# Down product of the expert layer taken one step later, in another bank, and the first norm earlier in the step

## What was changed

- The down product of a batch (`down_half`, 2 x 12 matmuls) leaves the second half of its step. It is done one step later (for batch i-3), in the bank PO, which PV of batch i-1 wrote and the turn on VectorE has read: one half after the first chunk of scores, the other after `max_chunk` 5. Its eviction, addition and store go one step later too, and X2 gets a third buffer. Batch 12, whose down product is now not done in the last step, gets it in the tail.
- `gate_up(1)` stands before `project_qk` on TensorE, and the second row mask before the turns of PV on VectorE. ScalarE evicts the gate and up products before Q and K.
- On VectorE the gating of the hidden rows stands before the first maximum; the two hidden masks stand later.
- The first norm of batch i+3: GpSimd takes its root at the start of the step, after the row masks of batch i-2; ScalarE scales it after the second exponential instead of after the tenth.

```diff
-        X2 = [sb(f"X2{p}", [P, NT, D], F32) for p in range(2)]
+        X2 = [sb(f"X2{p}", [P, NT, D], F32) for p in range(3)]
         def down_bank(bt, t):
-            return (MX[0], BC)[t] if ends(bt) else MX[1] if bt.b == NB - 2 else BB
+            return (MX[0], BC)[t] if ends(bt) else MX[1] if bt.b == NB - 2 else BB if bt.b == NB - 3 else PO
...
             def pv(bt, half):
                 if half == 0:
                     pe.wait_ge(s_v, bt.count(1, 1))
                     pe.wait_ge(s_exp, bt.count(NCH, NCH))
+                    if (due := bt.by(-3).count(1, 1)) is not None:
+                        pe.wait_ge(s_yc, due)
             def down_half(bt, t):
                 if t == 0:
                     pe.wait_ge(s_hm, bt.count(2, 2))
+                    pe.wait_ge(s_ot, bt.by(2).count(2, 1))
             def logits(bt):
                 elif (due := bt.by(-1).count(1, 1)) is not None and not ends(bt):
-                    pe.wait_ge(s_yc, due)
+                    pe.wait_ge(s_ht, due)
# TensorE, a step
                 gate_up(m2, 0)
+                gate_up(m2, 1)
                 project_qk(i2)
-                gate_up(m2, 1)
                 max_chunk(i1, 0)
                 max_chunk(i1, 1)
                 score_chunk(i0, 0)
+                down_half(m3, 0)
                 score_chunk(i0, 1)
                 max_chunk(i1, 2)
                 project_out(m1)
...
                 max_chunk(i1, 5)
+                down_half(m3, 1)
                 score_chunk(i0, 5)
...
                 score_chunk(i0, 8)
-                down_half(m2, 0)
                 max_chunk(i1, 9)
-                down_half(m2, 1)
                 x2_turn(m1)
# TensorE, the tail
             score_chunk(xl, 2)
+            down_half(xc, 0)
             project_out(xp)
+            down_half(xc, 1)
# ScalarE, a step
                 hidden_masks(m2)
-                qk(i2)
                 gates_scale(m2)
                 gate_tanh(m2)
+                qk(i2)
                 exps(i0, 0)
                 exps(i0, 1)
+                norm1(i3)
                 exps(i0, 2)
...
                 exps(i0, 8)
+                result(m3)
                 turned_x2(m1)
-                result(m2)
                 exps(i0, 9)
-                norm1(i3)
                 exps(i0, 10)
# ScalarE, the tail
             for n in range(3, 6):
                 exps(xl, n)
+            result(xc)
# VectorE, a step
                 rows_mask(m2, 0)
+                rows_mask(m2, 1)
                 out_turn(m1, 0)
                 out_turn(m1, 1)
-                rows_mask(m2, 1)
                 out_norm(m1)
                 out_scale(m1)
                 out_back(m1)
-                maxima(i1, 0)
                 hidden_gate(m2)
                 hidden_product(m2)
+                maxima(i1, 0)
                 maxima(i1, 1)
...
                 maxima(i1, 5)
+                maxima(i1, 6)
+                maxima(i1, 7)
                 hidden_mask_first(m2)
-                maxima(i1, 6)
-                hidden_mask_second(m2)
-                maxima(i1, 7)
                 maxima(i1, 8)
                 maxima(i1, 9)
+                hidden_mask_second(m2)
                 maxima(i1, 10)
# GpSimd, a step
+                if (due := m2.count(2, 2)) is not None:
+                    pool.wait_ge(s_xm, due)
+                rstd1(i3)
                 attention(m1)
                 hidden(m2)
                 qk(i2)
                 rstd2(m1)
                 rows2(m1)
-                rstd1(i3)
                 rows1(i3)
-                result(m2)
                 residual(i0)
+                result(m3)
```

More of the change, by code:

```diff
@@ L307, in run @@
                 step_all(i // 2, i % 2)
-        xd, xp, xl = [Batch(0, NB - k) for k in (3, 2, 1)]
+        xc, xd, xp, xl = [Batch(0, NB - k) for k in (4, 3, 2, 1)]
         def ends(bt):
@@ L471, in step_all @@
                 load_m(cur, (2, 3))
-                late = Batch(trip, u - 3)
+                late = Batch(trip, u - 4)
                 if late.there():
@@ L516, in _ @@
             load_m(xl, (2, 3))
-            store(Batch(0, NB - 4))
+            store(Batch(0, NB - 5))
+            store(xc)
             store(xd)
@@ L913, in step_all @@
             def step_all(trip, u):
-                i2, i1, i0, m1, m2 = [Batch(trip, u + k) for k in (2, 1, 0, -1, -2)]
+                i2, i1, i0, m1, m2, m3 = [Batch(trip, u + k) for k in (2, 1, 0, -1, -2, -3)]
                 score_chunk(m1, 14)
@@ L1260, in norm2 @@
                 for t in range(NT):
-                    copy(X2F[:, t, :], X2[bt.par][:, t, :], ACT.Identity, scale=RS2[:, t, :],
+                    copy(X2F[:, t, :], X2[bt.b % 3][:, t, :], ACT.Identity, scale=RS2[:, t, :],
                          bias=NM2[:, t, :]).then_inc(s_x2f, 1)
@@ L1330, in result @@
                     act.wait_ge(s_y[prev.par], due)
-                copy(Y[bt.par][:, :, :], BB[:, 0:NT * D].rearrange("p (t d) -> p t d", t=NT),
+                copy(Y[bt.par][:, :, :], PO[:, 0:NT * D].rearrange("p (t d) -> p t d", t=NT),
                      ACT.Copy).then_inc(s_yc, 1)
@@ L1367, in step_all @@
             def step_all(trip, u):
-                i3, i2, i1, i0, m1, m2 = [Batch(trip, u + k) for k in (3, 2, 1, 0, -1, -2)]
+                i3, i2, i1, i0, m1, m2, m3 = [Batch(trip, u + k) for k in (3, 2, 1, 0, -1, -2, -3)]
                 exps(m1, 14)
@@ L1584, in norm2 @@
                 apart(dve, bt)
-                normalise(bt, X2[bt.par], MV2, RS2, X2F, s_x2f)
+                normalise(bt, X2[bt.b % 3], MV2, RS2, X2F, s_x2f)
             def gates_scale(bt):
@@ L1646, in result_last @@
                     dve.wait_ge(s_y[xl.par], xl.by(-2).half(16, 16))
-                v.tensor_tensor(Y[xl.par][:, t, :], down_bank(xl, t)[:, D * t:D * t + D], X2[xl.par][:, t, :],
+                v.tensor_tensor(Y[xl.par][:, t, :], down_bank(xl, t)[:, D * t:D * t + D], X2[xl.b % 3][:, t, :],
                                 ALU.add).then_inc(s_yf, 1)
@@ L1793, in attended @@
                 dve.wait_ge(s_xbb, bt.count(1, 1))
-                if (due := bt.by(-2).count(1, 1)) is not None:
+                if (due := bt.by(-3).count(1, 1)) is not None:
                     dve.wait_ge(s_yf, due)
-                v.tensor_tensor(X2[bt.par][:, :, :], wo_bank(bt)[:, 0:NT * D].rearrange("p (t d) -> p t d", t=NT),
+                v.tensor_tensor(X2[bt.b % 3][:, :, :], wo_bank(bt)[:, 0:NT * D].rearrange("p (t d) -> p t d", t=NT),
                                 XBB[:, :, :], ALU.add).then_inc(s_x2, 1)
@@ L1805, in ln2_stats @@
                 for t in range(NT):
-                    v.bn_stats(ST2[:, t, :], X2[bt.par][:, t, :]).then_inc(s_ln2, 1)
+                    v.bn_stats(ST2[:, t, :], X2[bt.b % 3][:, t, :]).then_inc(s_ln2, 1)
             def ln2_aggregate(bt):
@@ L1826, in result @@
                 v.tensor_tensor(Y[bt.par][:, :, :], down_bank(bt, 0)[:, 0:NT * D].rearrange("p (t d) -> p t d", t=NT),
-                                X2[bt.par][:, :, :], ALU.add).then_inc(s_yf, 1)
+                                X2[bt.b % 3][:, :, :], ALU.add).then_inc(s_yf, 1)
             def logits_max(bt):
@@ L1998, in _ @@
             maxima(x2, 6)
+            maxima(x2, 7)
             norm2(x0)
-            maxima(x2, 7)
             maxima(x2, 8)
@@ L2155, in result @@
                 apart(pool, bt)
-                g.tensor_tensor(Y[bt.par][:, :, :], Y[bt.par][:, :, :], X2[bt.par][:, :, :],
+                g.tensor_tensor(Y[bt.par][:, :, :], Y[bt.par][:, :, :], X2[bt.b % 3][:, :, :],
                                 ALU.add).then_inc(s_yf, 1)
```

## The program it belongs to

```python
# attention, on layernorm(x): 16 heads of 8 channels
attn = jnp.einsum('bhld,bhrd->bhlr', q, k) * scale
dist = jnp.clip(arange(L)[None, :] - arange(L)[:, None], -64, 8) + 64
rel = jnp.einsum('bhld,lrd->bhlr', q, dist_emb[dist]) * scale
out = softmax(attn + rel) @ v          # per head
x = x + out @ Wo.T + bo
# experts, on layernorm(x): 8 experts, the best one only
logits = x @ gate_w.T
sel, rw = argmax(logits), sigmoid(max(logits))
for e in range(8):
    xs = x * (rw * (sel == e))[:, None]
    out = out + (xs @ w_up[e].T) * silu(xs @ w_gate[e].T) @ w_down[e].T
x = x + out
```

## Baseline

| | before |
|---|---|
| time, median of 3 runs | 438.04 us (436.5 to 438.79) |
| profiled execution: time, span of the core | 438.03 us, 436.1 us |
| granted TensorE clock, mean | 0.992 |
| busy: PE / PEld / DVE / ACT / POOL | 92% / 81% / 81% / 67% / 42% |
| chain that ended last: PE / DVE / ACT / issue | 55% / 24% / 10% / 8% |

### One profiled run, no edit

One profiled execution on the slowest core, in us unless ns is written; L12 is line 12 of the kernel. 1 busy time (PEld: TensorE's weight loads), 2 busy tenths in 40 slices (PEclk: granted clock), 3 DMA queues, 4 the chain that ended last, 5 costly groups with the idle time before them and its releaser, 6 DMA issues.

```text
span 436.1 us, 18770 instructions
## 1 busy us (share of the span) xinstructions
PE 403.1 (92%) x7827; PEld 352.3 (81%) x7827; DVE 353.8 (81%) x901; ACT 293.7 (67%) x607; POOL 184.5 (42%) x320
## 2 busy tenths in 40 slices
PE   8898887999999999999999999999999999999846
PEld 3797677898989888888989898888889898888625
DVE  4888467788898897888898997978888888878775
ACT  7555647686878778686868786886868686657221
POOL 4669425171726455361717254452717161411010
PEclk9999899999999999999999999999999999999998
DMA  8411847758492929376594929284675739000000
GB/s 252 133 27 40 235 62 232 114 178 167 142 203 76 233 58 259 70 221 127 164 182 137 206 70 239 55 250 85 209 126 188 147 130 207 12 4 14 8 8 26
DMA packets 84277, 57.77 MB, mean 132 GB/s; under 512 B 7776, under 2 KB 76256, under 8 KB 84064
## 3 DMA queue, kind: packets, MB, share of 16 engines
q1 hardware_dynamic: 82848, 56.51, 51.4%
q10 hardware_dynamic: 1344, 0.06, 0.3%
HBM read 31.31 MB, written 24.77 MB: 129 GB/s over the span
## 4 chain that ended last, share of the span: by engine, by line
PE 55%; DVE 24%; ACT 10%; issue 8%; POOL 2%; DMA 1%; DVEq 0%; ACTq 0%; POOLq 0%
DVE MXR L1742 12%; PE PO L700 7%; PE MX L560 6%; PE BC L700 6%; PE MX L566 5%; PE SC L560 5%; ACT PT L1118 5%; PE BA L538 4%; PE BA L540 3%; PE BA L539 3%; PE SC L566 3%; ACT XNF L1250 2%; DVE HM L1775 2%; PE BB L538 1%; DVE ST L1806 1%
## 5 line engine op out<-in xcount | busy, mean ns | idle before, releaser
L1742 DVE TRANSPOSE_TENSOR_REDUCE MXR<-MX 128x16 f32<-128x512 f32 x256 | 176.8, 704 | 44.9 <-PE MX L566 42.2
L1118 ACT ACTIVATE PT<-SC 128x512 f32<-128x512 f32 x248 | 140.1, 597 | 36.7 <-PE SC L566 31.3
L560 PE MATMUL MX<-Z,K 128*128 128x128 f16 (+1 forms) x1056 | 102.7, 217 | 11.3 <-DVE MXR L1742 7.6
L560 PE MATMUL SC<-Z,K 128*128 128x128 f16 x992 | 95.9, 216 | 2.5 <-ACT PT L1118 1.3
L560 PEld LDWEIGHTS MX<-Z,K 128*128 128x128 f16 x1056 | 64.6, 97 | 20.7 <-DVE MXR L1742 17.0
L566 PE MATMUL MX<-R,TZ 128*128 128x64 f16 x1354 | 69.5, 192 | 0.0
L560 PEld LDWEIGHTS SC<-Z,K 128*128 128x128 f16 x992 | 62.7, 97 | 5.5 <-ACT PT L1118 5.4
L566 PE MATMUL SC<-R,TZ 128*128 128x64 f16 x1270 | 65.1, 192 | 0.0
L2090 POOL TENSOR_SCALAR OC<-OC 128x256 f16<-128x256 f32 x14 | 5.7, 404 | 124.2 <-DVE OC L1725 124.2
L566 PEld LDWEIGHTS MX<-R,TZ 128*128 128x128 f16 x1354 | 56.6, 97 | 0.0
L566 PEld LDWEIGHTS SC<-R,TZ 128*128 128x128 f16 x1270 | 53.1, 97 | 0.0
(11 more groups left out here) (288 smaller groups left out, 869.5 us busy)
## 6 DMA issues: line engine op xcount, KB each, us to landing
turned_q<-QA SPq DMA_DIRECT2D x28, 512.0 KB, 4.3
R<-turned_q SPq DMA_DIRECT2D x56, 256.0 KB, 5.6
K<-wide_k SPq DMA_DIRECT2D x14, 384.0 KB, 6.6
flat_q<-QK SPq DMA_DIRECT2D x28, 128.0 KB, 2.0
Z<-flat_q SPq DMA_DIRECT2D x56, 64.0 KB, 3.6
wide_k<-QK SPq DMA_DIRECT2D x14, 192.0 KB, 2.0
XF<-in_x SPq DMA_DIRECT2D x16, 128.0 KB, 4.2
XB<-in_x SPq DMA_DIRECT2D x16, 128.0 KB, 3.7
```

What stands on the lines that cost most here:

```text
L560: last = mm(o[:, :, split:QR], keys_of, moving[:, :, split:QR], start=g == 0 and not split, stop=g == NG - 1 and not groups, skip_group_ch ...
L1118: copy(PT[:, rt, :, QR * lb:QR * lb + QR], score_bank(bt, n)[:, :].rearrange("p (h l) -> p h l", h=NH), ACT.Exp, scale=SCALE).then_inc(s_e ...
L1742: v.tensor_reduce(MXR[:, rt, :].rearrange("p (j g b) -> p g j b", j=4, b=8)[:, :, :, lb], MX[n % 2][:, :].rearrange("p (h l) -> p h l", l= ...
```

## Timing with the edit

The edit cost 1.4% of the run time.

| | before | after |
|---|---|---|
| time, median | 437.50 us (4 runs) | 443.17 us (4 runs, 442.14 to 445.41) |
| ratio to before, 95% interval | | 1.0135 (1.0086 to 1.0183) |
| span of the profiled execution | 436.1 us | 441.4 us |
| granted TensorE clock, mean | 0.992 | 0.996 |
| one step in the middle (start of PV to start of the next PV) | 24.04 us | 24.43 us |

The kernel became slower by 1.35%. By the last rows, the 5.30 us that the span grew are -0.76 us ahead of the steps' first PV, +4.78 us in the steps, and +1.28 us in the tail. The down product of batch 12 is the one that moved from the steps to the tail.

A forecast was written before the change was run, and what follows sets the result against it. TensorE was taken to bound the steps, but not alone, with VectorE and ScalarE making it wait. Thirteen steps at 0.5 us won give 6.5 us, less some 0.5 us for the tail: 438 - 6 = 432 us, range 427 to 437.5 us.

The forecast's parts named there:

- strongest way to the other side: Early down product delays output projection, second norm and its turn by up to half its length; 0.3 us a step lost, 442 us; slower: 0.10.
- 0.5 to 0.6 us a step are won: TensorE's holes in each of thirteen steps: 0.3 us for the mask goes, and about 0.3 of the other 1.3 us.
- The hidden gate goes into VectorE's idle time: VectorE, before its first maximum: the change puts the hidden gate into the 0.93 us that VectorE idles there.
- The first norm delays early exponentials: ScalarE: the first norm, 0.88 us, leaves the late exponentials and delays early ones, so part of the waiting only moves.
- GpSimd's earlier root lies in idle time: GpSimd, in each step: the first norm's root, taken earlier, falls in idle time; no size given.
- the second row mask frees 0.3 us: TensorE's wait for the second row mask: the mask comes before it is wanted, freeing 0.3 us a step.
- The tail costs 0.5 us: Tail, after the thirteen steps: one more down product and eviction there cost some 0.5 us.

## Afterwards

### Why the prediction was wrong

The prediction was 432 us, with 427 to 437.5 us as its range; measured was 443.17 us against 437.5 us, 1.35% slower. As its strongest way to the other side, with a tenth of the chances, it named the effect that decided, a later turn of the second norm, and 442 us for it. It led it over the output projection, though, and that is not the path that the runs show.

Times below are counted from the start of PV, the product that opens a step. The turn of the second norm is a transposition on TensorE; it needs the scaling of that norm by ScalarE and then its split by GpSimd.

**The main cause.** The down product (24 matmuls, 1.3 us) was moved from just ahead of the turn of the second norm to the early part of the step. Its second half now stands right ahead of the chunk of scores 5. That chunk starts 1.26 us later, by ScalarE's order the scaling of the second norm 0.71 us later, and its split ends 0.66 us later. In both kernels the turn starts 0.06 us behind the end of the split, so it comes 0.66 us later as well; behind it 0.27 us are won back (0.21 us with the down product alone moved), and a step takes 24.43 us instead of 24.04 us. And as the work that had stood ahead of the turn is gone, what TensorE wins ahead of it turns into waiting, 1.32 us a step. With the down product moved and the other orders of a step as before, the kernel took 442.8 us, 1.1% above before. With the changed kernel's scaling of the second norm one place sooner on ScalarE it took 439.7 us, and the wait at the turn fell from 1.32 to 0.85 us. With the second half alone put back ahead of the turn (and the hidden masks, which would wait for it, later) the chunk of scores 5 came 0.67 us sooner and the split ended 16.99 us behind PV, against 17.55 in the changed kernel and 16.89 before. The other 0.59 us of the chunk's delay stay with both halves put back; they come with the other new orders, and the split was then only 0.12 us later than before.

**"0.5 to 0.6 us a step are won."** This is the step that failed. It added up the holes of TensorE that the change closes, let a fraction of them count, and took that fraction for time won. That part was even too careful: holes of 1.1 us a step closed. But a hole that closes is worth something only up to the next point at which TensorE has to meet another engine. The trace of the kernel before showed that point without slack: the split of the second norm ended at 238.59, the down product's last matmul started at 238.52, the turn at 238.65. What TensorE wins ahead of it can only become a wait there. The sum had no term for it, and the wait between weight loads there grew from 0.1 to 1.4 us, by more than the 1.1 us that were won.

**"Set early, the down product holds back the output projection, and so the turn."** The rival said up to half of the product's length, and 0.66 us is half of 1.3 us. As its path did not come out, that is luck. The output projection starts 0.6 us later in the changed kernel, but just as much later when both halves of the down product are back ahead of the turn (9.68 us behind PV in both, 9.07 before), and then the split is on time but for 0.12 us. What GpSimd makes of that projection for the second norm was ready at 14.47 us, sooner than before (14.73), and the scaling started only at 15.48 us, behind ScalarE's exponentials and copies of queries. With the down product alone moved the two paths were closer: 15.11 and 15.39 us.

**"The hidden gate goes into VectorE's idle time."** It went there, but it was not free. It waits 0.5 us for ScalarE, and the first maximum behind it starts 8.44 us behind PV instead of 7.82. With the down product back ahead of the turn, TensorE waits 0.91 us for that maximum ahead of its third chunk; in the changed kernel the first half of the down product leaves 0.24 us of it.

**"The first norm delays early exponentials."** It did not reach the second norm. With the first norm put back, the scaling of the second norm started at 15.48 us behind PV, exactly as with it early: the idle time of ScalarE ahead of the third exponential, 0.90 us without the first norm and 0.13 us with it, took it in. The kernel then took 449.97 us, 2.7% above before, so the early first norm wins 1.4% in the changed kernel. That holds beside the late hidden masks, one of which slows the late root on GpSimd from 0.23 to 0.67 us in its first instruction. With the masks of before and the down product early, the late first norm cost nothing that shows: 442.8 us, against 443.17 us for the whole change.

**"GpSimd's earlier root lies in idle time", "the second row mask frees 0.3 us".** Both held. GpSimd is idle for 8.51 us ahead of the root in the changed kernel, and TensorE's 0.3 us for the mask are gone.

**"The tail costs 0.5 us."** The right sign, less than half of the size: 1.28 us. ScalarE's eviction alone is 0.40 us. The size of the 24 matmuls was missed: both halves stand between the chunks of scores 2 and 3, and ScalarE has nothing else to do before chunk 3. Its exponential of that chunk (`PT<-MX`, behind `GE`), first in the tail of the changed kernel, then in that of before:

```profile
402.80 0.60 ACT L1124 ACTIVATE PT<-MX 128x512 f32<-128x512 f32 x1 [1.10 <-PE MX L561]
...
404.25 0.40 ACT L1337 ACTIVATE Y<-PO 128x256 f32<-128x256 f32 x1
```

```profile
397.58 0.59 ACT L1118 ACTIVATE PT<-MX 128x512 f32<-128x512 f32 x1
```

It starts 9.52 us behind PV instead of 8.32 us. That the 1.20 us come from TensorE's program order is read from these rows; no run had the tail alone put back. The sum of 1.28 us is less sure: in the traces of the six other kernels the same tail took 47.4 to 49.9 us.

**What the down product's new place gives in return.** With both halves back ahead of the turn and the hidden masks moved out of their way, the kernel took 440.8 us, 0.7% above before (interval 0.5 to 1.0%), and with only the second half back 441.1 us. So the rest of the change does not win either: there the waits ahead of chunks of maxima came to 1.5 us a step, against 1.0 us before. The early down product fills them and pays at the turn. In the trace of the kernel with both halves back, the thirteen steps take 1.8 us more than before and the tail 1.5 us more (48.4 against 46.8 us), so what is left of its loss lies in both. That the gate's place on VectorE causes 0.91 us of the waits is read from the trace; no run had the gate alone put back.

The Trainium skill, Perfetto Trace Analysis, section Identifying the Most-Contended Engine, says that the busy share of matmuls is no good measure of how near TensorE is to its limit, and that the busy share of the weight loads is a better one. This case agrees: the matmuls' busy time of a step fell from 23.46 to 22.85 us while the step grew by 0.39 us, and the weight loads' stayed (20.89 and 20.93 us).

### What to carry to other kernels

Work that stands right ahead of a wait is part of the schedule: before moving it, look at when the operand of the next instruction is ready, and if it comes within a tenth of a microsecond of the turn, as here, shorten that operand's chain first. Holes of a bound engine may be added up only as far as the next such meeting point. And ask what the moved work now stands in front of: 0.7 us of matmuls right ahead of one chunk of scores made the second norm's split 0.56 us later, while the other 0.7 us, set where TensorE had to wait anyway, did not delay it at all.

### What the runs showed of the hardware

GpSimd and VectorE slow each other where a product of two operands in SBUF on VectorE meets work on GpSimd. In the kernel before, the second norm's root (`RS`) took 0.99 us and the product behind it (`NM`) 0.61 us while VectorE made the hidden masks (`HM`); in the changed kernel, where the masks come later, the same took 0.71 and 0.20 us. The reductions of VectorE (`MXR`), which ran beside the root in the changed kernel, did not slow it. In the kernel before, with the masks inside the root:

```profile
234.52 0.65 DVE L1775 TENSOR_TENSOR HM<-HT,MH 128x1024 f16<-128x1024 f16 x1
...
234.75 0.99 POOL L2119 TENSOR_TENSOR RS<-VE,HALF 128x2 f32<-128x2 f32 x1
...
235.73 0.64 DVE L1775 TENSOR_TENSOR HM<-HT,MH 128x1024 f16<-128x1024 f16 x1
```

The masks then met the splits instead. One step of the changed kernel:

```profile
236.18 0.71 POOL L2126 TENSOR_TENSOR RS<-VE,HALF 128x2 f32<-128x2 f32 x1
...
236.97 0.20 POOL L2128 TENSOR_TENSOR NM<-VE,RS 128x2 f32<-128x2 f32 x1
...
237.95 0.65 DVE L1782 TENSOR_TENSOR HM<-HT,MH 128x1024 f16<-128x1024 f16 x1
...
239.75 1.04 DVE L1782 TENSOR_TENSOR HM<-HT,MH 128x1024 f16<-128x1024 f16 x1
...
240.21 0.85 POOL L2097 TENSOR_SCALAR XN<-XNF 128x256 f16<-128x256 f32 x1
```

The second mask, issued inside the split `X2N` (239.58 to 240.25), took 1.04 us instead of 0.65, and the next split (`XN`), issued inside that mask, 0.85 us instead of 0.41. So the new order of the masks took about 0.7 us out of GpSimd's part of the second norm, which did not come through to the turn, as ScalarE was the later one there; and it cost VectorE some 0.4 us of a step.

The Trainium skill, SBUF — State Buffer, section Who interferes with whom, says that a VectorE instruction with two inputs in SBUF contends with a GpSimd instruction that reads SBUF, and that the one that was issued later blocks until the other is done. The trace agrees, to about 0.1 us: from the end of the split at 240.25 the mask still took 0.54 us, against the 0.65 us that the first one took alone, so only 0.11 us of it had passed in the 0.50 us beside the split.
